# Rows of the second and third norm made by ScalarE instead of VectorE, and one value load moved up its queue

## The chip, the cores and the metric

The kernel runs on one core of a Trainium2 chip. The time is the device time of one execution in microseconds (us); what is compared is the median of several executions. Five engines of the core work side by side, each through its own list of instructions in order, and wait for each other by semaphores: TensorE (PE in the profile, its weight loads PEld), VectorE (DVE), ScalarE (ACT), GpSimd (POOL) and SyncE (SP), which here only issues transfers.

## The reference

Two transformer layers on x of 4 x 256 tokens by 512 numbers, four additions to x in turn, each of a function of the normalized x:

```python
x = x + _L0_xattn_ref(_layernorm(x, axis=-1), ctx_4096, ...)   # attention with a context, 32 heads
x = x + _L0_ffn_ref(_layernorm(x, axis=-1), ...)               # base product + router + 8 experts of rank 16
x = x + _L1_xattn_ref(_layernorm(x, axis=-1), ctx_4096, ...)   # attention, 32 heads, 64 context tokens per batch
x = x + _L1_ffn_ref(_layernorm(x, axis=-1), ...)               # gated feed-forward, 1792 hidden numbers
```

The norm is `(x - m) / sqrt(v + eps)` over the 512 numbers of a token.

## The kernel before

The 1024 tokens are eight tiles of 128 (tt = 0 to 7), two tiles to each of four batches (b = 0 to 3). Every float32 factor of a matrix product is split into a high part and the rest (hi and lo), and every product is three matmuls: hi by hi, lo by hi, hi by lo (`product`, lines 1765 to 1767).

The code of each engine is written out by hand in one list per engine; nothing is scheduled by a program. So an instruction that waits holds up everything that is written behind it on its engine.

The four norms are numbered q = 0 to 3. For a batch b of norm q the work goes through these helpers:

- `ln_stats` (VectorE, L1292 and L1295): mean and variance of two tiles, once the additions to x that they need are done (L1365 for q = 1, L1490 for q = 2).
- `ln_std` (ScalarE, L894): the square root, for which the Sqrt table must be loaded (`load_table`, L859, switches between Sqrt and Exp).
- `ln_scale` (VectorE, L1302): the reciprocal; for q = 3 also a `shift`, minus mean times reciprocal (L1305).
- the rows of xn, the normalized tokens: for q = 0 to 2 by `ln_apply` on VectorE (L1316), for q = 3 by `ln_rows` on ScalarE (L903). xn holds four tiles.
- `ln_T` (TensorE, L1806): four transposes for a tile into one PSUM bank (banks 2 and 3 in turn for q = 1; for q = 2 tiles 2 and 3 have banks 0 and 1). A bank is taken again only when `ln_lo` of the tile before in it is done.
- `ln_hi` (ScalarE, L910) and `ln_lo` (VectorE, L1323): the hi and lo part of the transposed tile, from the bank.

Around the second norm (q = 1) TensorE runs the last two steps of the first attention, then, in this order: `ln_T` of batch 0, the attention's last step, `ln_T` of batch 1, `router_lora` of tiles 0 and 1 (which waits for the split router weights, f0_weights(0), L1428 on VectorE), `ln_T` of batches 2 and 3, `router_lora` of tiles 2 to 7, and the base product of the feed-forward. ScalarE's list there is `ln_std(1, 0)`, `ln_std(1, 1)`, `ln_hi(1, 0)`, the router weights' hi part, `ln_std(1, 2)`, `ln_hi(1, 1)`, `ln_std(1, 3)`, the Exp table, two router results (L1017), `ln_hi(1, 2)` and `ln_hi(1, 3)`.

Around the third norm (q = 2) the tiles come out of the feed-forward's last sums, and then the second attention begins (`folded`, with semaphores a1). It is a list of 32 steps t with a lag between their parts: at step t TensorE multiplies keys with query weights for t, takes scores for s = t - 4, transposes probabilities for t - 5 (`probs_T`, L2013), and makes values for s (`values`: the value tile V1 by the output weights). GpSimd splits the query weights of each step (L752 to L763) and the output weights (L771, L773), and multiplies probabilities by the reciprocal row sum (L745); the transposes of step t wait for that of step t - 1. `values` of step 4 is the first, and waits for V1's first half, parity 0.

SP's list of the second attention (`step` in `folded_loads`): at each step the query weights (L574, waits for the split two steps ago), at some the keys (L579) and output weights (L588), and at steps with k % 4 = 2 the next values by four transfers (L596, L598).

Of the kernel before, what the change touches and what calls it, by code (L numbers as in the profile page):

```python
# [21 lines left out]
ACT = mybir.ActivationFunctionType  # L22
# [4 lines left out]
B, L, D = 4, 256, 512  # L27
S2 = 64
TOK = B * L
NT = TOK // P  # L30
# [14 lines left out]
KV0, KV1 = 4, 8  # L45
# [8 lines left out]
def wait(eng, sem, count):  # L54

    if isinstance(count, int) and count <= 0:
        return
    eng.wait_ge(sem, count)


def build(nc, x, ctxT, wq0, wk0, wv0, wo0, wbT, bb, rl, lbT, wq1T, wkv1, bkv, wo1, bo,
          gateT, upT, downT, gs, us, ds, out):
    with ExitStack() as ctx:
        def sb(name, shape, dt=F32):
            return ctx.enter_context(nc.sbuf_tensor(name, shape, dt))

        def sem(name):
            return ctx.enter_context(nc.semaphore(name))


        xres = sb("xres", [P, NT, D])
        xn = sb("xn", [P, 4, D])
# [15 lines left out]
        mv = sb("mv", [P, NT, 2])  # L88
        std = sb("std", [P, NT])
        rstd = sb("rstd", [P, NT])  # L90
        shift = sb("shift", [P, NT])
# [183 lines left out]
        ln_xn, ln_T_done, ln_shift = sem("ln_xn"), sem("ln_T"), sem("ln_shift")  # L275
# [130 lines left out]
        def _(sp):  # L406
# [155 lines left out]
            def folded_loads():  # L562

                a = a1
                wo_rows = wo1.rearrange("(g q j p) n -> g q p j n", q=2, j=2, p=P)
                wo_place = (wo_raw, kv_val)

                def step(i, k):
                    t = UNROLL * i + k
                    known = isinstance(t, int)  # L570
                    g = 2 * i + k // B
                    if not known or t < STEPS1:
                        wait(sp, a.wq_split[k % 2], 4 * i + k // 2)
                        sp.dma_start(wq_wide[:, k % 2, 0:D + 1], wq1T[t]).then_inc(a.wq_in[k % 2], 16)  # L574
                        if k % B == 0:

                            if not known or g >= 2:
                                sp.wait_ge(a.kw, 2 * GH * g - 2 * GH)
                            sp.dma_start(K1[:, :, k // B % 2, :].bitcast(F32),  # L579
                                         kscr1[g].rearrange("p z b k -> p z (b k)")).then_inc(a.k_in[k // B % 2], 16)  # L580
                    if k % B < 2 and (not known or 1 <= g <= KV1):

                        if known and t == B:
                            sp.wait_ge(f0_split, 3)
                        if known and t == B + 1:
                            sp.wait_ge(f0_hwT, 2)
                        wait(sp, a.wo_split[k % B], g - 1)
                        sp.dma_start(wo_place[k % B][:], wo_rows[g - 1, k % B]).then_inc(a.wo_in[k % B], 16)  # L588
                    if k % B == 2 and (not known or 1 <= g <= KV1):

                        if not known or g >= 3:
                            sp.wait_ge(a.vw, 8 * g - 14)
                        par = (k // B + 1) % 2
                        for z in range(2):
                            src = vscr1[g - 1, :, z].rearrange("p (m c) k -> p m c k", c=2)
                            sp.dma_start(V1[:, z, par, :, 0:2 * S2].bitcast(F32),  # L596
                                         src.rearrange("p m c k -> p m (c k)")).then_inc(a.v_in[par], 16)
                            sp.dma_start(V1[:, z, par, :, 2 * S2:3 * S2].bitcast(F32), src[:, :, 0, :]).then_inc(a.v_in[par], 16)  # L598

                sp.wait_ge(a0.wq_split[0], PAIRS)  # L600
                sp.wait_ge(a0.wq_split[1], PAIRS)
                sp.wait_ge(a0.wo_added, 2 * STEPS)
                for n in range(4):
                    sp.wait_ge(kv_stored[n], stored(len(kv_blocks), n))
                for t in range(UNROLL):
                    step(0, t)
                with sp.Fori(1, STEPS1 // UNROLL) as i:
                    for k in range(UNROLL):
                        step(i, k)
                for t in range(STEPS1, STEPS1 + B):  # L610
                    step(t // UNROLL, t % UNROLL)
# [237 lines left out]
        def _(act):  # L849
# [7 lines left out]
            def load_table(function):  # L857

                act.activation(table_out[:], eps[:, 0:1], function)  # L859
# [29 lines left out]
            def ln_std(q, b):  # L889

                act.wait_ge(ln_var, B * q + b + 1)
                if q == 0 and b == 0:
                    act.wait_ge(consts, 3)
                act.activation(std[:, TPB * b:TPB * b + TPB], mv[:, TPB * b:TPB * b + TPB, 1], ACT.Sqrt,  # L894
                               bias=eps[:, 0:1]).then_inc(ln_std_done, 1)

            def ln_rows(q, b):

                act.wait_ge(ln_shift, b + 1)
                for tt in range(TPB * b, TPB * b + TPB):  # L900
                    if tt >= 4:
                        act.wait_ge(ln_T_done, NT * q + tt - 3)
                    act.activation(xn[:, tt % 4, :], xres[:, tt, :], ACT.Identity, bias=shift[:, tt:tt + 1],  # L903
                                   scale=rstd[:, tt:tt + 1]).then_inc(ln_xn, 1)

            def ln_hi(q, b):

                for tt in range(TPB * b, TPB * b + TPB):
                    act.wait_ge(ln_T_done, NT * q + tt + 1)
                    act.activation(xnT_hi[:, :, tt * P:(tt + 1) * P],  # L910
                                   psLN[q][tt][:].rearrange("p (d t) -> p d t", d=DT), ACT.Copy).then_inc(ln_hi_done, 1)
# [90 lines left out]

            act.wait_ge(a0.pv, STEPS)
            ln_std(1, 0)
            ln_std(1, 1)
            ln_hi(1, 0)
            act.activation(rlw[:, 0, :], rl_raw[:], ACT.Copy).then_inc(f0_hi, 1)
            ln_std(1, 2)
            ln_hi(1, 1)
            ln_std(1, 3)  # L1010
            load_table(ACT.Exp)
            for tt in range(NT):
                if tt == 2:
# [14 lines left out]
                act.activation(hwT[:, 0, 512 * n:512 * n + 512], psT[n][:], ACT.Copy).then_inc(f0_hwT_hi, 1)  # L1028

            ln_std(2, 0)  # L1030
            ln_std(2, 1)
            ln_std(2, 2)
            ln_hi(2, 0)
            ln_std(2, 3)
            load_table(ACT.Exp)
            ln_hi(2, 1)
            ln_hi(2, 2)

            def folded():
# [214 lines left out]
        def _(dve):  # L1254
# [43 lines left out]
            def ln_scale(q, b):  # L1298

                dve.wait_ge(ln_std_done, B * q + b + 1)  # L1300
                cols = slice(TPB * b, TPB * b + TPB)
                dve.reciprocal(rstd[:, cols], std[:, cols]).then_inc(ln_rstd, 1)  # L1302
                if q == 3:
                    dve.wait_ge(ln_rstd, B * q + b + 1)
                    dve.scalar_tensor_tensor(shift[:, cols], mv[:, cols, 0], -1.0, rstd[:, cols], ALU.mult,  # L1305
                                             ALU.mult).then_inc(ln_shift, 1)

            def ln_apply(q, b):

                ln_scale(q, b)  # L1310
                dve.wait_ge(ln_rstd, B * q + b + 1)
                for tt in range(TPB * b, TPB * b + TPB):
                    if tt >= 4:
                        dve.wait_ge(ln_T_done, NT * q + tt - 3)
                    d0 = 1 if q == 2 else 0
                    dve.tensor_scalar(xn[:, tt % 4, d0:D], xres[:, tt, d0:D], mv[:, tt, 0:1], rstd[:, tt:tt + 1],  # L1316
                                      ALU.subtract, ALU.mult).then_inc(ln_xn, 1)

            def ln_lo(q, b):
# [28 lines left out]
            def attention():  # L1348
# [62 lines left out]
                for t in range(STEPS, STEPS + 7):  # L1411
                    step(t // UNROLL, t % UNROLL)

                    b = t - STEPS - 3
                    if b in (1, 2):
                        ln_apply(1, b - 1)
                    if b == 2:
                        ln_lo(1, 0)
                    if b >= 0:
                        ln_stats(1, b)  # L1420
                    if b == 2:
                        f0_weights(0)
# [5 lines left out]
                dve.tensor_tensor(dst[:, 1, :], src, dst[:, 0, :], ALU.subtract).then_inc(f0_split, 1)  # L1428

            attention()  # L1430
            ln_apply(1, 2)
            ln_lo(1, 1)
            ln_apply(1, 3)
            ln_lo(1, 2)
            ln_lo(1, 3)
            f0_weights(1)
# [50 lines left out]
            for b in range(B):  # L1487
                for tt in range(TPB * b, TPB * b + TPB):
                    dve.wait_ge(f0_sum, tt + 1)
                    dve.tensor_tensor(xres[:, tt, :], psKV[tt % 4][:], xres[:, tt, :], ALU.add).then_inc(f0_added, 1)  # L1490
                ln_stats(2, b)
                if b >= 2:
                    ln_lo(2, b - 2)
                ln_apply(2, b)
            ln_lo(2, 2)

            def folded():
# [791 lines left out]
```

## Time and profile before

| what | value |
|---|---|
| median of 3 executions | 1370.27 us (1369.78 to 1371.28) |
| the profiled execution's own time | 1367.06 us |
| its span, first to last instruction | 1365.3 us |
| TensorE matmul busy | 1321.0 us, 97% of the span |
| VectorE, ScalarE, GpSimd busy | 906.0, 734.3, 633.0 us (66, 54, 46%) |
| mean granted TensorE clock | 0.994 of full |

Line numbers (L1806) are those of the kernel before. Rows of a timeline give the start in us, the length in us, the engine, the line, the operation, out<-in, and in brackets the time for which the engine stood idle before it and who ended that. A length of a row "x2" is that of both together.

### The profile page before, as it was taken

The page shows a single profiled execution, that of the slowest core. Times are in us where ns is not written, and L with a number is a line of the kernel's source. Part 1 is how long each engine was busy: PE and PEld are TensorE (multiplying, and loading weights), DVE is VectorE, ACT ScalarE, POOL GpSimd, SP SyncE. Part 2 cuts the span into 40 slices and gives each one's busy share as a digit, 9 for nine tenths or more (in the row PEclk, how much of TensorE's full clock was granted, in tenths as well). Part 3 has the DMA queues.
Part 4 walks back from the last instruction along what each step waited for, and adds up shares of the span by engine and source line. Part 5 has one row for each costly group of instructions (what it writes and reads, how often), then busy time and mean ns, then how long its engine had stood idle before and what let it go on. Part 6 is the DMA issues. An engine that isn't in the chain of part 4 may idle for free. (4 is left out here: it accounts for less than half of the span.)

```text
span 1365.3 us, 24787 instructions
## 1 busy us (share of the span) xinstructions
PE 1321.0 (97%) x7320; PEld 1149.5 (84%) x7320; DVE 906.0 (66%) x1910; ACT 734.3 (54%) x1990; POOL 633.0 (46%) x944
## 2 busy tenths in 40 slices
PE   7989999999999999999999897999999998899999
PEld 6889888888888888888888687999999986688887
DVE  6436666666666666666666766777877777776675
ACT  6556545554554545455445334777777776644541
POOL 2204554445545445544454114866666522455442
PEclk9999999999999999999999999999999999999999
DMA  7783101211012101121000102322222110121101
GB/s 245 239 254 120 32 24 39 67 42 31 31 33 71 35 31 31 33 86 35 15 15 0 51 28 74 90 82 82 75 79 81 58 47 32 55 70 47 46 31 62
DMA packets 73277, 88.60 MB, mean 65 GB/s; under 512 B 14210, under 2 KB 44930, under 8 KB 73092
## 3 DMA queue, kind: packets, MB, share of 16 engines
q1 hardware_dynamic: 73220, 87.91, 20.5%
q8 instruction: 28, 0.46, 0.1%
q14 instruction: 29, 0.24, 0.1%
HBM read 71.10 MB, written 16.78 MB: 64 GB/s over the span
## 5 line engine op out<-in xcount | busy, mean ns | idle before, releaser
L1765 PE MATMUL bank<-arena 128*128 128x512 f32 (+2 forms) x1024 | 371.9, 363 | 6.3 <-issue 2.4
L1767 PE MATMUL bank<-arena 128*128 128x512 f32 (+2 forms) x1024 | 366.3, 358 | 0.0
L1766 PE MATMUL bank<-arena 128*128 128x512 f32 (+2 forms) x1024 | 365.5, 357 | 0.0
L1371 DVE TENSOR_REDUCE negmax<-bank 128x1 f32<-128x320 f32 x256 | 125.8, 491 | 215.4 <-PE bank L1767 215.4
L974 ACT ACTIVATE arena<-bank 128x384 fp32r<-128x384 f32 x256 | 126.1, 493 | 239.3 <-PE bank L1869 239.0
L1765 PEld LDWEIGHTS bank<-arena 128*128 128x128 f32 x1024 | 193.5, 189 | 44.3 <-issue 6.5
L711 POOL TENSOR_SCALAR prob<-prob,rinv 128x64 f32<-128x64 f32 x256 | 81.6, 319 | 321.0 <-DVE rinv L1402 321.0
L1766 PEld LDWEIGHTS bank<-arena 128*128 128x128 f32 x1024 | 193.7, 189 | 34.8
L1767 PEld LDWEIGHTS bank<-arena 128*128 128x128 f32 x1024 | 193.4, 189 | 26.3
L1765 PE MATMUL bank<-xnT_hi,arena 128*128 128x512 f32 x392 | 164.8, 420 | 6.0 <-DVE kv_val L1624 2.5
L1394 DVE TENSOR_TENSOR arena<-bank,arena 128x384 fp32r<-128x384 f32 x256 | 141.0, 551 | 23.9 <-ACT arena L974 23.9
L715 POOL TENSOR_SCALAR prob<-prob,rinv 128x320 f32<-128x320 f32 x256 | 136.6, 533 | 43.2 <-POOL prob L711 43.2
L1767 PE MATMUL bank<-xnT_lo,arena 128*128 128x512 f32 x392 | 154.7, 395 | 0.0
L1766 PE MATMUL bank<-xnT_hi,arena 128*128 128x512 f32 x392 | 154.6, 394 | 0.0
L982 ACT ACTIVATE prob<-bank,negmax 128x320 f32<-128x320 f32 x256 | 134.0, 523 | 3.7 <-DVE negmax L1371 3.6
L1869 PE MATMUL bank<-ident,prob 128*128 128x128 f32 x768 | 125.0, 271 | 0.0
L1765 PE MATMUL bank<-arena,xnT_hi 128*128 128x256 f32 (+1 forms) x384 | 114.6, 298 | 8.3 <-ACT kv_val L883 5.4
L1766 PE MATMUL bank<-arena,xnT_lo 128*128 128x256 f32 (+1 forms) x384 | 113.8, 296 | 0.0
L1767 PE MATMUL bank<-arena,xnT_hi 128*128 128x256 f32 (+1 forms) x384 | 113.8, 296 | 0.0
L1050 ACT ACTIVATE prob<-bank,negmax 128x64 f32<-128x64 f32 x256 | 76.5, 324 | 49.9 <-DVE negmax L1504 49.6
L1869 PEld LDWEIGHTS bank<-ident,prob 128*128 128x128 f32 x768 | 99.6, 141 | 1.8
L1064 ACT ACTIVATE arena<-bank 64x512 fp32r<-64x512 f32 x128 | 76.0, 594 | 29.8 <-PE bank L1767 27.5
(201 smaller groups left out, 2620.0 us busy)
## 6 DMA issues: line engine op xcount, KB each, us to landing
wo_raw<-wo SPq DMA_DIRECT2D x24, 512.0 KB, 3.5
wq_wide<-wq1T SPq DMA_DIRECT2D x32, 256.5 KB, 2.7
wq_wide<-wq SPq DMA_DIRECT2D x32, 256.0 KB, 2.7
vscr<-arena SPq DMA_DIRECT2D x24, 256.0 KB, 3.3
arena<-kscr SPq DMA_DIRECT2D x24, 256.0 KB, 3.4
kscr<-arena SPq DMA_DIRECT2D x8, 512.0 KB, 3.0
arena<-vscr SPq DMA_DIRECT2D x16, 256.0 KB, 3.2
kv_val<-wo SPq DMA_DIRECT2D x8, 512.0 KB, 3.6
```

Of the source, the lines that this page charges most:

```text
L711: pool.tensor_scalar(prob[:, r, keys:keys + S2], prob[:, r, keys - S2:keys], rinv[:, r, 0:1], 1.0, ALU.mult, ALU.mult).then_inc(a.norm, 1)
L715: pool.tensor_scalar(prob[:, r, 0:keys], prob[:, r, 0:keys], rinv[:, r, 0:1], 1.0, ALU.mult, ALU.mult).then_inc(a.norm, 1)
L974: act.activation(PT[:, 0, (k - 3) % 2, 0:nkt, u * P:(u + 1) * P], psT[u % 2][:, 0:nkt * P].rearrange("p (t q) -> p t q", t=nkt), ACT.Copy) ...
L982: act.activation(prob[:, r, 0:keys], psS[u % 2][:, 0:keys], ACT.Exp, bias=negmax[:, r, 0:1], accum_out=rowsum[:, r, 0:1]).then_inc(a.exp, 1)
L1050: act.activation(prob1[:, r, to * S2:to * S2 + S2], psS[u][:, h * S2:h * S2 + S2], ACT.Exp, bias=negmax[:, r, h:h + 1], accum_out=rowsum[: ...
L1064: act.activation(vw_place(0, k, hh, half), vw_banks(s)[hh][S2 * half:S2 * half + S2, :], ACT.Copy).then_inc(a.vw_hi, 1)
L1371: dve.tensor_reduce(negmax[:, r, 0:1], psS[u % 2][:, 0:keys], AX, ALU.max, negate=True).then_inc(a.negmax, 1)
L1394: dve.tensor_tensor(PT[:, 1, (k - 3) % 2, 0:nkt, cols], psT[u % 2][:, 0:nkt * P].rearrange("p (t q) -> p t q", t=nkt), PT[:, 0, (k - 3) % ...
L1765: pe.matmul(dst, wT[0], mv_[0], start=first, stop=False)
L1766: pe.matmul(dst, wT[1], mv_[0], start=False, stop=False)
L1767: return pe.matmul(dst, wT[0], mv_[1], start=False, stop=last)
L1869: last = pe.transpose(psT[u % 2][:, kt * P:(kt + 1) * P], prob[:, r, kt * P:(kt + 1) * P], ident[:])
```

## The change

It does two things. First, for the second and third norm VectorE no longer makes the rows of xn. `ln_scale` now also makes the shift for q = 1 and 2 (one small instruction more per batch), and `ln_rows` on ScalarE makes the rows as scale times input plus shift. Second, the first values V1 of the second attention are loaded in step 1 of SP's list, not in step 6.

```diff
-                    if k % B == 2 and (not known or 1 <= g <= KV1):
+                    if k % B == 2 and (not known or 2 <= g <= KV1) or known and t == 1:
+                        if known and t == 1:
+                            g = 1
...
-                        par = (k // B + 1) % 2
+                        par = 0 if known and t == 1 else (k // B + 1) % 2
...
             def ln_rows(q, b):
-                act.wait_ge(ln_shift, b + 1)
+                act.wait_ge(ln_shift, B * (q - 1) + b + 1)
+                if q == 2 and b == 0:
+                    act.wait_ge(ln_T_done, 2 * NT)
+                d0 = 1 if q == 2 else 0
                 for tt in range(TPB * b, TPB * b + TPB):
                     if tt >= 4:
                         act.wait_ge(ln_T_done, NT * q + tt - 3)
-                    act.activation(xn[:, tt % 4, :], xres[:, tt, :], ACT.Identity, bias=shift[:, tt:tt + 1],
+                    act.activation(xn[:, tt % 4, d0:D], xres[:, tt, d0:D], ACT.Identity, bias=shift[:, tt:tt + 1],
...
             ln_std(1, 0)
+            ln_rows(1, 0)
             ln_std(1, 1)
+            ln_rows(1, 1)
             ln_hi(1, 0)
             act.activation(rlw[:, 0, :], rl_raw[:], ACT.Copy).then_inc(f0_hi, 1)
             ln_std(1, 2)
+            ln_rows(1, 2)
             ln_hi(1, 1)
             ln_std(1, 3)
+            ln_rows(1, 3)
             load_table(ACT.Exp)
...
             ln_std(2, 0)
+            ln_rows(2, 0)
             ln_std(2, 1)
+            ln_rows(2, 1)
             ln_std(2, 2)
             ln_hi(2, 0)
+            ln_rows(2, 2)
             ln_std(2, 3)
             load_table(ACT.Exp)
             ln_hi(2, 1)
+            ln_rows(2, 3)
             ln_hi(2, 2)
...
-                if q == 3:
+                if q:
                     dve.wait_ge(ln_rstd, B * q + b + 1)
                     dve.scalar_tensor_tensor(shift[:, cols], mv[:, cols, 0], -1.0, rstd[:, cols], ALU.mult,
...
                     if b in (1, 2):
-                        ln_apply(1, b - 1)
+                        ln_scale(1, b - 1)
                     if b == 2:
                         ln_lo(1, 0)
...
-            ln_apply(1, 2)
+            ln_scale(1, 2)
             ln_lo(1, 1)
-            ln_apply(1, 3)
+            ln_scale(1, 3)
             ln_lo(1, 2)
...
                 if b >= 2:
                     ln_lo(2, b - 2)
-                ln_apply(2, b)
+                ln_scale(2, b)
             ln_lo(2, 2)
```

ScalarE's list at the second norm from `ln_std(1, 1)` on, before the change (mv is mean and variance, std the root, xnT_hi the hi part of `ln_hi`, arena<-rl_raw the router weights' hi part):

```order
L894 ACTIVATE std<-mv,eps 128x2 [waits ln_var]
L910 ACTIVATE xnT_hi<-bank 128x4x128 [waits ln_T] x2
L1007 ACTIVATE arena<-rl_raw 128x544
L894 ACTIVATE std<-mv,eps 128x2 [waits ln_var]
L910 ACTIVATE xnT_hi<-bank 128x4x128 [waits ln_T] x2
L894 ACTIVATE std<-mv,eps 128x2 [waits ln_var]
L859 ACT_TABLE_LOAD
```

The same place in the changed kernel up to the table load, where the lines are numbered anew (L896 is `ln_std`, L908 the rows, L915 `ln_hi`):

```order
L896 ACTIVATE std<-mv,eps 128x2 [waits ln_var]
L908 ACTIVATE xn<-xres,shift,rstd 128x512 [waits ln_shift]
L908 ACTIVATE xn<-xres,shift,rstd 128x512
L915 ACTIVATE xnT_hi<-bank 128x4x128 [waits ln_T] x2
L1014 ACTIVATE arena<-rl_raw 128x544
L896 ACTIVATE std<-mv,eps 128x2 [waits ln_var]
L908 ACTIVATE xn<-xres,shift,rstd 128x512 [waits ln_T,ln_shift]
L908 ACTIVATE xn<-xres,shift,rstd 128x512 [waits ln_T]
L915 ACTIVATE xnT_hi<-bank 128x4x128 [waits ln_T] x2
L896 ACTIVATE std<-mv,eps 128x2 [waits ln_var]
L908 ACTIVATE xn<-xres,shift,rstd 128x512 [waits ln_T,ln_shift]
L908 ACTIVATE xn<-xres,shift,rstd 128x512 [waits ln_T]
```

The rows of a batch now stand ahead of the hi parts of the batch before, and those of batch 3 ahead of the table load. At the third norm ScalarE's list before, from `ln_std(2, 3)` on (the four hi parts are those of tiles 2 to 5, arena<-bank is the first work of the second attention):

```order
L894 ACTIVATE std<-mv,eps 128x2 [waits ln_var]
L859 ACT_TABLE_LOAD
L859 ACTIVATE table_out<-eps 128x1
L910 ACTIVATE xnT_hi<-bank 128x4x128 [waits ln_T] x4
L1083 ACTIVATE arena<-bank 128x2x256 [waits a1_kw] x4
```

and in the changed kernel (L861 is the table load, L1096 the attention's work):

```order
L896 ACTIVATE std<-mv,eps 128x2 [waits ln_var]
L861 ACT_TABLE_LOAD
L861 ACTIVATE table_out<-eps 128x1
L915 ACTIVATE xnT_hi<-bank 128x4x128 [waits ln_T] x2
L908 ACTIVATE xn<-xres,shift,rstd 128x511 [waits ln_T,ln_shift]
L908 ACTIVATE xn<-xres,shift,rstd 128x511 [waits ln_T]
L915 ACTIVATE xnT_hi<-bank 128x4x128 [waits ln_T] x2
L1096 ACTIVATE arena<-bank 128x2x256 [waits a1_kw] x4
```

The rows of batch 3 have come between the hi parts of batch 1 and those of batch 2. SP's list at the start of the second attention, as a difference (vscr holds the values, wq1T the query weights):

```order
 L574 DMA wq_wide<-wq1T 128x513
+L598 DMA arena<-vscr 128x2x128
+L600 DMA arena<-vscr 128x2x64
+L598 DMA arena<-vscr 128x2x128
+L600 DMA arena<-vscr 128x2x64
 L574 DMA wq_wide<-wq1T 128x513 [waits a1_wq_split0]
 L574 DMA wq_wide<-wq1T 128x513 [waits a1_wq_split1]
```

The four transfers of V1 moved from behind the query weights of step 6 to behind those of step 1; they have no wait of their own.

## Rows read from the trace of the kernel before

**Rows 1.** The page, part 1: busy us (share of the span) x instructions.

```profile
PE 1321.0 (97%) x7320; PEld 1149.5 (84%) x7320; DVE 906.0 (66%) x1910; ACT 734.3 (54%) x1990; POOL 633.0 (46%) x944
```

**Rows 2.** Timeline of TensorE around the second norm.

```profile
774.16 1.11 PE L1806 MATMUL bank<-ident,xn 128*128 128x128 f32 x8 [0.81 <-DVE xn L1316]
775.03 0.48 PE L1765 MATMUL bank<-arena 128*128 128x512 f32 x1
...
779.23 1.22 PE L1806 MATMUL bank<-ident,xn 128*128 128x128 f32 x8 [1.22 <-DVE xnT_lo L1323]
781.76 0.58 PE L1765 MATMUL bank<-arena,xnT_hi 128*128 128x256 f32 x1 [1.30 <-DVE arena L1428]
...
788.23 1.23 PE L1806 MATMUL bank<-ident,xn 128*128 128x128 f32 x8 [1.07 <-DVE xnT_lo L1323]
789.21 0.36 PE L1765 MATMUL bank<-arena,xnT_hi 128*128 128x256 f32 x1
```

**Rows 3.** Timeline of VectorE around the second norm.

```profile
773.37 0.15 DVE L1302 RECIPROCAL rstd<-std 128x2 f32<-128x2 f32 x1
773.56 1.00 DVE L1316 TENSOR_SCALAR xn<-xres,mv,rstd 128x512 f32<-128x512 f32 x2
...
775.89 1.49 DVE L1365 TENSOR_TENSOR xres<-bank,xres 128x512 f32<-128x512 f32 x2
777.30 0.15 DVE L1302 RECIPROCAL rstd<-std 128x2 f32<-128x2 f32 x1
...
778.40 1.28 DVE L1323 TENSOR_TENSOR xnT_lo<-bank,xnT_hi 128x512 fp32r<-128x512 f32 x2
...
783.63 0.13 DVE L1302 RECIPROCAL rstd<-std 128x2 f32<-128x2 f32 x1
```

**Rows 4.** Timeline of ScalarE behind the second norm's last root.

```profile
784.06 1.28 ACT L859 ACT_TABLE_LOAD   x1
...
785.46 0.27 ACT L1017 ACTIVATE rl_out<-bank 128x136 f32<-128x136 f32 x1
```

**Rows 5.** Timeline of VectorE at the fourth norm, batch 1.

```profile
1130.85 0.16 DVE L1302 RECIPROCAL rstd<-std 128x2 f32<-128x2 f32 x1
...
1133.28 1.29 DVE L1323 TENSOR_TENSOR xnT_lo<-bank,xnT_hi 128x512 fp32r<-128x512 f32 x2 [1.46 <-ACT xnT_hi L910]
```

**Rows 6.** Timeline of ScalarE at the fourth norm, batch 1.

```profile
1131.24 1.52 ACT L903 ACTIVATE xn<-xres,shift,rstd 128x512 f32<-128x512 f32 x2 [1.08 <-DVE shift L1305]
1132.67 1.06 ACT L910 ACTIVATE xnT_hi<-bank 128x512 fp32r<-128x512 f32 x2
```

**Rows 7.** Busy us by stretch: length, PE, PEld, DVE, ACT, POOL, granted clock, DMA share, GB/s.

```profile
781.76:785.00 3.24, 3.24 (x15) 3.24 (x16) 3.20 (x9) 1.87 (x4) 0.00 (x0) 0.50 0.45 114
...
852.23:857.00 4.77, 4.77 (x21) 4.40 (x22) 3.19 (x6) 2.37 (x4) 4.69 (x4) 0.64 0.20 55
```

**Rows 8.** Timeline of TensorE, third norm to step 6 of the second attention.

```profile
838.64 1.33 PE L1806 MATMUL bank<-ident,xn 128*128 128x128 f32 x8 [3.91 <-DVE xnT_lo L1323]
...
852.23 0.47 PE L1765 MATMUL bank<-arena 128*128 128x512 f32 x1 [1.89 <-DMA arena<-vscr]
...
858.07 0.64 PE L2013 MATMUL bank<-ident,prob 128*128 128x128 f32 x4
...
865.33 0.47 PE L1765 MATMUL bank<-arena,cT_hi 128*128 128x512 f32 x1 [0.48 <-DVE arena L1522]
```

**Rows 9.** Timeline of VectorE at the third norm, batch 3.

```profile
836.70 0.15 DVE L1302 RECIPROCAL rstd<-std 128x2 f32<-128x2 f32 x1
...
837.81 1.28 DVE L1323 TENSOR_TENSOR xnT_lo<-bank,xnT_hi 128x512 fp32r<-128x512 f32 x2
```

**Rows 10.** Timeline of ScalarE at the third norm, hi parts of tiles 2 to 5.

```profile
834.89 2.04 ACT L910 ACTIVATE xnT_hi<-bank 128x512 fp32r<-128x512 f32 x4
```

**Rows 11.** Timeline of GpSimd, steps 4 to 6 of the second attention.

```profile
842.87 1.04 POOL L752 TENSOR_TENSOR wq_wide<-wq_wide 128x511 f32<-128x511 f32 x1 [3.13 <-PE bank L1767]
...
856.82 1.18 POOL L745 TENSOR_TENSOR prob<-prob,rinv 128x256 f32<-128x256 f32 x2
```

More of the change, by code:

```diff
@@ L1314, in ln_apply @@
                         dve.wait_ge(ln_T_done, NT * q + tt - 3)
-                    d0 = 1 if q == 2 else 0
-                    dve.tensor_scalar(xn[:, tt % 4, d0:D], xres[:, tt, d0:D], mv[:, tt, 0:1], rstd[:, tt:tt + 1],
+                    dve.tensor_scalar(xn[:, tt % 4, :], xres[:, tt, :], mv[:, tt, 0:1], rstd[:, tt:tt + 1],
                                       ALU.subtract, ALU.mult).then_inc(ln_xn, 1)
```

## Prediction

> **What bounds the kernel now.** I read the page first: TensorE is busy for 97% of the span [rows 1], so a change elsewhere counts only where TensorE stands idle. Then the waits of TensorE by stage, and at the two norms that change the timelines of each engine. Around the second norm TensorE stands idle four times, 0.81, 1.22, 1.30 and 1.07 us [rows 2]. The reader is to see that the first wait is for rows of xn, the second and fourth for a lo part on VectorE that frees a PSUM bank, the third for the split router weights, which stand behind the lo part on VectorE. At the third norm it waits 3.91 us for the lo part of batch 2, and then 1.89 us for the load of V1 [rows 8]. Behind such waits the granted clock is at the lower of its two levels: 0.50, that is 1.2 GHz, from 781.76 to 785.00 us, and 0.64 on average from 852.23 to 857.00 [rows 7].
>
> So the chain that counts at a norm runs in a circle: reciprocal (VectorE), rows, transposes (TensorE), hi (ScalarE), lo (VectorE), next transposes. Rows on VectorE come off VectorE's part of it, but hi and rows now share ScalarE's list, in the order in which they are written.
>
> **The change, step by step: second norm.** The fourth norm already makes its rows in the new way, so its rows give the prices, with the same Sqrt table. From the reciprocal's start to the rows' start takes 1131.24 - 1130.85 = 0.39 us (with the shift between), a pair of rows lasts 1.52 us, the next instruction of ScalarE starts 1132.67 - 1131.24 = 1.43 after the pair's start, and lo starts 1133.28 - 1132.67 = 0.61 after hi [rows 5, 6]. Where hi is written behind rows, lo so comes 0.39 + 1.43 + 0.61 = 2.43 us after the reciprocal.
>
> Batch 0: before, reciprocal at 773.37, second row ready at 773.56 + 1.00 = 774.56, and TensorE's next step at 775.03 [rows 2, 3], 0.47 later. Now the second row is ready at 773.37 + 0.39 + 1.52 = 775.28, the step starts at 775.75, 0.72 later.
>
> Batch 1: its reciprocal at 777.30 stands behind two additions which take 1.49 us [rows 3], where two operations of that size take 1.28 (the lo pair); the second waits for the first half of that same TensorE step. So it moves by 0.72 to 778.02. ScalarE's list has the rows of batch 1 ahead of the hi part of batch 0, which was free to go before. Lo of batch 0 comes at 778.02 + 2.43 = 780.45 instead of 778.40, 2.05 later. TensorE's transposes of batch 1 follow lo by 779.23 - 778.40 = 0.83: 781.28. The router weights and the first router product (781.76) move by the same 2.05, as does the reciprocal of batch 2, 783.63 to 785.68.
>
> Batch 2: hi of batch 1 now stands behind the rows of batch 2, so lo of batch 1 is at 785.68 + 2.43 = 788.11, and the reciprocal of batch 3 behind that lo pair, 1.28 later, at 789.39.
>
> Batch 3: rows, then 789.39 + 0.39 + 1.43 = 791.21 the table load, which was hidden and now follows them. It holds ScalarE for 785.46 - 784.06 = 1.40, then two router results of 0.27 [rows 4]: hi of batch 2 at 793.15, lo at 793.76, transposes of batch 3 at 794.59. The router product behind them comes 789.21 - 788.23 = 0.98 later [rows 2], at 795.57 instead of 789.21: **6.36 us** later. From there to the third norm TensorE runs nearly without a gap, so nothing hides it; the routing on VectorE and the base product both move with the router.
>
> Clock: the transposes of batch 2 end about 788.11 + 0.83 + 0.98 = 789.92, so TensorE stands idle for 4.7 us. Waits of 1.22 and 1.30 close together, with little work between, had the stretch of 3.24 us at 0.50 behind them [rows 2, 7], which costs half of it, 1.62. I take one more such stretch in the router products, with bounds of 0 and 3.2 (two). The old stretch in the first router products stays, under the new wait. Second norm: 6.36 + 1.62 = **8.0 us**.
>
> **Third norm.** The rows of batches 0 to 2 have slack, as TensorE comes to their transposes only between base products. In batch 3 hi of tiles 4 and 5, which went at once with the four of [rows 10], now stands behind the rows: reciprocal at 836.70, lo at 836.70 + 2.43 = 839.13 instead of 837.81 [rows 9]: **1.3 us** on TensorE's 3.91 us wait. The clock falls behind that wait as it did.
>
> **V1.** The load's wait goes: 1.89 us, and with it the slow stretch, 4.77 x (1 - 0.64) = 1.72: 3.6 us. What is late next is GpSimd: its normalization for the first probabilities runs from 856.82 to 858.00, and TensorE's transposes that need it start at 858.07 [rows 8, 11], without an idle time, but only 0.07 later. GpSimd has worked without a gap since 842.87, when it was released by TensorE's key product of step 2 [rows 11], which is ahead of V1 and does not move with it. So TensorE arrives 3.6 us early and waits there; the gain is 0.07 at most. The clock then falls behind this wait instead: + 1.62, less the wait of 0.48 at 865.33 [rows 8], which TensorE, later now, does not meet: **+1.1 us**, bounds -0.5 and +1.6. On SP the four transfers go past the waits of steps 2 to 6 (for split query weights, and for the feed-forward's weights and routing); they have none of their own, and behind them the query weights of step 2 wait for GpSimd anyway, so they delay nothing.
>
> The shifts, eight small operations of 0.2 us or so on VectorE, lie inside the 2.43. What VectorE saves, 1.00 us for a pair [rows 3], ends no wait, as its next work waits for ScalarE.
>
> **The price of the place.** By the rows a pair costs 1.52 on ScalarE against 1.00 on VectorE [rows 3, 6]. The Trainium skill, page "ScalarE: Activation LUTs", section "Rules for kernel authors", gives adds and multiplies to VectorE, not to ScalarE; that speaks against this change, by each operation's length. By that rule alone the sum would be eight pairs times 0.52, 4.2 us, an estimate; by the rows the order of ScalarE's list makes it more.
>
> **Sum.** 8.0 + 1.3 + 1.1 = 10.4 us. On the profiled execution's 1367.06 (span 1365.3 and 1.8 around it) that gives 1377.5. This execution was 3.2 us faster than the median shown, 1370.27; on the median it is 1380.7 us.
>
> **Rivals.**
> First, V1's gain stands: TensorE's arrival at 858.07 so soon behind GpSimd is chance, and GpSimd is early enough in the changed kernel. For it: no idle time is shown there; against it: 0.07 us is all the slack. Then 8.0 + 1.3 - 3.6 = +5.7: 1376.0.
> Second, on the other side, faster: VectorE's freed time counts and hi is not held. The waits 1.22, 1.30 and 1.07 and the slow stretch 1.62 go, and V1's 3.6: -8.8, 1361.5. It decides at hi of batch 0: if the rows of batch 1 were out before hi could go, hi would lose nothing. The transposes of batch 0 end at 775.75, so the reciprocal of batch 1 would have to start at 775.75 - 0.39 - 1.43 = 773.93, 4.1 us ahead of 778.02, and the additions before it wait for TensorE.
> Third, nothing to measure: only the first delay of 2.05 stands, later ones meet waits that were there, and V1 gains 3.6: 2.05 + 1.3 - 3.6 = -0.2, 1370.0. Against it: each batch's chain starts from the lo of the one before.
> Fourth, only the rows' length counts: eight pairs at 0.52, with no gain from V1: +4.2, 1374.4. Against it: three pairs of the third norm have slack, and the other five delay by their place in the list, not by their length alone.
>
> **Chances and range.** A measurement of this kernel tells 0.2% (2.7 us) from no change. My forecast 0.70 (1377.5 without any new slow stretch, 6.36 + 1.3 - 0.5, to 1382.3 with one more at the second norm), V1's gain stands 0.11, rows' length alone 0.06, nothing 0.06, faster 0.07. The range 1375.0 to 1383.0 holds the first two, 0.81. Faster 0.07, same 0.06, slower 0.87.
>
> **What would show it.** Right: TensorE idle for 2 to 3 us before the transposes of batch 1 and 4 to 5 us before those of batch 3 of the second norm, each ended by a lo part which follows a hi part behind rows; 5 us before those of batch 3 of the third; no wait for the load of V1, but one of about 3.5 us for GpSimd before L2013 of step 5. Wrong: if hi follows its transposes at once, or if GpSimd's normalization comes earlier against the key product of step 2, the first or the third term falls.

## The result, and the profile after

The changed kernel takes 1381.74 us, median of 4 executions (1381.21 to 1382.24), where the kernel before, run beside it, took 1370.78 (1369.78 to 1371.79): ratio 1.008, interval 1.0062 to 1.0097, 10.96 us slower. Its profiled execution took 1381.21, with a span of 1379.4 us.

Part 1 of the page after; against [rows 1] ScalarE gained 11 us, VectorE lost 4.5, TensorE is 6 us longer busy with as many instructions:

```profile
PE 1327.2 (96%) x7320; PEld 1156.4 (84%) x7320; DVE 901.5 (65%) x1902; ACT 745.5 (54%) x2006; POOL 632.8 (46%) x944
```

Lines are numbered anew: L1818 is the transposes of a norm (L1806 before), L1777 to L1779 the products (L1765 to L1767), L2025 the transposes of probabilities (L2013), L908 the rows, L915 the hi parts, L1335 the lo parts. TensorE's timeline after, from the second norm to step 6 of the second attention:

```profile
769.40 0.47 PE L1777 MATMUL bank<-arena 128*128 128x512 f32 x1 [1.52 <-issue]
...
778.21 1.36 PE L1818 MATMUL bank<-ident,xn 128*128 128x128 f32 x8 [1.26 <-ACT xn L908]
...
784.84 1.35 PE L1818 MATMUL bank<-ident,xn 128*128 128x128 f32 x8 [2.54 <-DVE xnT_lo L1335]
787.37 0.58 PE L1777 MATMUL bank<-arena,xnT_hi 128*128 128x256 f32 x1 [1.18 <-DVE arena L1440]
...
797.96 1.94 PE L1818 MATMUL bank<-ident,xn 128*128 128x128 f32 x8 [4.26 <-DVE xnT_lo L1335]
...
809.63 0.40 PE L1969 MATMUL bank<-brow,ones_r 128*128 128x512 f32 x1
...
851.76 1.94 PE L1818 MATMUL bank<-ident,xn 128*128 128x128 f32 x8 [5.26 <-DVE xnT_lo L1335]
859.70 0.39 PE L1777 MATMUL bank<-arena,xnT_hi 128*128 128x256 f32 x1 [1.41 <-DVE arena L1567]
...
871.57 1.12 PE L2025 MATMUL bank<-ident,prob 128*128 128x128 f32 x4 [3.04 <-POOL prob L747]
```

Against [rows 2]: the waits of 1.22 and 1.07 us before the transposes of batches 1 and 3 are now 2.54 and 4.26. Against [rows 8]: 3.91 at the third norm is now 5.26, the wait for V1's load is gone, and a wait of 3.04 for GpSimd stands where there was none.

These times can't be subtracted as they stand. The first row, a product with an idle time of 1.52 us ahead of it, lies ahead of every changed instruction and is in every trace; it stands at 769.40 here and at 765.82 before. The 3.58 us between them arose ahead of everything that was changed, and vary with the execution (last section). So all traces below are compared **from this landmark**. From it to the end of the span the kernel before took 599.48 us, the changed one 610.00: **+10.52 us** in the traces, beside the +10.96 of the medians.

ScalarE's timeline after, from the rows of batch 1 of the second norm on:

```profile
781.97 1.52 ACT L908 ACTIVATE xn<-xres,shift,rstd 128x512 f32<-128x512 f32 x2 [2.93 <-DVE shift L1318]
783.40 1.06 ACT L915 ACTIVATE xnT_hi<-bank 128x512 fp32r<-128x512 f32 x2
...
789.60 1.52 ACT L908 ACTIVATE xn<-xres,shift,rstd 128x512 f32<-128x512 f32 x2 [2.57 <-DVE shift L1318]
791.02 1.06 ACT L915 ACTIVATE xnT_hi<-bank 128x512 fp32r<-128x512 f32 x2
...
793.22 1.52 ACT L908 ACTIVATE xn<-xres,shift,rstd 128x512 f32<-128x512 f32 x2 [0.96 <-DVE shift L1318]
794.76 1.28 ACT L861 ACT_TABLE_LOAD   x1
...
796.49 1.08 ACT L915 ACTIVATE xnT_hi<-bank 128x512 fp32r<-128x512 f32 x2
```

Each hi pair starts when the rows ahead of it in the list are out, and the last one behind rows and table load. The transposes of batch 0 were done at 778.21 + 1.36 = 779.57; its hi parts came at 783.40, behind rows that had themselves waited 2.93 us for their shift. VectorE's timeline at the same place:

```profile
781.59 0.15 DVE L1315 RECIPROCAL rstd<-std 128x2 f32<-128x2 f32 x1
...
784.00 1.29 DVE L1335 TENSOR_TENSOR xnT_lo<-bank,xnT_hi 128x512 fp32r<-128x512 f32 x2 [2.06 <-ACT xnT_hi L915]
...
797.12 1.29 DVE L1335 TENSOR_TENSOR xnT_lo<-bank,xnT_hi 128x512 fp32r<-128x512 f32 x2 [3.93 <-ACT xnT_hi L915]
```

From the reciprocal to the lo part it is 784.00 - 781.59 = 2.41 us; the prediction took 2.43 from the fourth norm [rows 5, 6]. VectorE stands idle for 2.06 and 3.93 us: the work taken off it left a gap. Busy time by stretch after (columns as in [rows 7]):

```profile
798.00:802.00 4.00, 4.00 (x19) 4.00 (x20) 1.79 (x3) 1.19 (x2) 0.11 (x1) 0.50 0.21 66
...
851.76:856.00 4.24, 4.24 (x20) 4.24 (x21) 4.24 (x8) 3.17 (x7) 0.00 (x0) 0.50 0.82 238
871.50:876.00 4.50, 4.43 (x22) 4.22 (x23) 1.90 (x4) 2.72 (x9) 4.04 (x7) 0.66 0.01 2
```

Behind the two longest waits the granted clock is at its lower level, 0.50, that is 1.2 GHz, and behind the one for GpSimd it is there for most of the stretch.

### The profile page after: what moved, and what is told of

The parts are those of the page before. It is cut to its first block and busy times, and to the rows that moved or that the text cites. A ratio compares the mean times of both kernels' runs of the same rounds, so it can differ in the third digit from the quotient of the medians.

```text
span 1379.4 us, 24796 instructions
## 1 busy us (share of the span) xinstructions
PE 1327.2 (96%) x7320; PEld 1156.4 (84%) x7320; DVE 901.5 (65%) x1902; ACT 745.5 (54%) x2006; POOL 632.8 (46%) x944
## 5 line engine op out<-in xcount | busy, mean ns | idle before, releaser
L1777 PE MATMUL bank<-arena 128*128 128x512 f32 (+2 forms) x1024 | 372.6, 364 | 4.4 <-issue 2.4
L1779 PE MATMUL bank<-arena 128*128 128x512 f32 (+2 forms) x1024 | 366.7, 358 | 0.0
L1777 PEld LDWEIGHTS bank<-arena 128*128 128x128 f32 x1024 | 194.3, 190 | 42.0 <-issue 4.3
L1779 PEld LDWEIGHTS bank<-arena 128*128 128x128 f32 x1024 | 193.9, 189 | 26.3
L1777 PE MATMUL bank<-xnT_hi,arena 128*128 128x512 f32 x392 | 165.0, 421 | 6.0 <-DVE kv_val L1636 2.5
L1779 PE MATMUL bank<-xnT_lo,arena 128*128 128x512 f32 x392 | 154.7, 395 | 0.0
L1777 PE MATMUL bank<-arena,xnT_hi 128*128 128x256 f32 (+1 forms) x384 | 115.7, 301 | 7.8 <-ACT kv_val L885 5.1
L1779 PE MATMUL bank<-arena,xnT_hi 128*128 128x256 f32 (+1 forms) x384 | 114.7, 299 | 0.0
```

The costliest lines, as they stand in the source:

```text
L1777: pe.matmul(dst, wT[0], mv_[0], start=first, stop=False)
L1779: return pe.matmul(dst, wT[0], mv_[1], start=False, stop=last)
```

## The experiments

All were run beside the kernel before, in three groups: beside e1 to e4 it took 1369.35 us (22 executions), beside e5 to e8 1369.85 (35), beside e9 and e10 1369.77 (21). In the table wo is the first output weights of the second attention. "Trace" is the difference from the landmark to the end of the span, in the one profiled execution.

| kernel | median, us | ratio, interval | trace, us |
|---|---|---|---|
| after | 1381.74 | 1.0080, 1.0062 to 1.0097 | +10.52 |
| e1 V1 early alone | 1370.82 | 1.0002, 0.9993 to 1.0011 | +2.46 |
| e2 rows alone | 1378.25 | 1.0065, 1.0052 to 1.0078 | +9.44 |
| e3 after, with hi ahead of rows | 1374.01 | 1.0031, 1.0020 to 1.0043 | +4.40 |
| e4 e3, with the table load later | 1373.10 | 1.0027, 1.0017 to 1.0036 | +0.80 |
| e5 V1 and wo early | 1369.72 | 1.0001, 0.9991 to 1.0010 | +0.03 |
| e6 wo early alone | 1370.12 | 1.0002, 0.9993 to 1.0011 | +0.60 |
| e7 e4, with wo early | 1368.58 | 0.9995, 0.9986 to 1.0005 | -0.84 |
| e8 e4, run once more | 1371.87 | 1.0013, 1.0003 to 1.0023 | +4.36 |
| e9 e4, GpSimd's split waits | 1370.69 | 1.0005, 0.9996 to 1.0014 | +1.94 |
| e10 e7, GpSimd's split waits | 1368.96 | 0.9993, 0.9984 to 1.0002 | -0.28 |

**e1: the kernel before, with the edit of V1's load alone.**

```diff
-                    if k % B == 2 and (not known or 1 <= g <= KV1):
+                    if k % B == 2 and (not known or 2 <= g <= KV1) or known and t == 1:
```

> The kernel before with V1's load moved to step 1 and nothing else. Theory (GpSimd holds the transposes of step 5, whose probabilities it normalizes 15 us after TensorE's key product of step 2, whatever V1 does): the wait of 1.89 us for V1 goes, a wait of about 3.6 us for GpSimd comes ahead of the transposes of step 5, and a stretch at half clock follows it: +1.1 us against before, between -0.5 and +1.6. Rival (the load was the limit and its wait is gained): -3.6 us, and no new wait.

No gain of 3.6 us: 1.0002. TensorE's timeline of e1 at the first probabilities:

```profile
864.05 1.11 PE L2015 MATMUL bank<-ident,prob 128*128 128x128 f32 x4 [2.97 <-POOL prob L747]
```

V1's wait of 1.89 is gone, and GpSimd's normalization ends the wait of 2.97 that stands there now. Of the trace's +2.46, 1.33 had arisen ahead of the third norm, where nothing was changed: the first router products ran longer at the lower clock in this execution (granted clock 0.72 from 790.0 to 793.8 us, where before had 1.00 from 785.0 to 788.2).

**e2: the changed kernel, with V1's load back in step 6** (the lines of e1 the other way round).

> The changed kernel with V1's load back in step 6: only the rows of the second and third norm move to ScalarE. Theory (hi parts stand behind rows in ScalarE's list): +9.3 us against before, at most +9.9, with the wait for V1 back at about 1.9 us and none for GpSimd. Rival (V1's early load gives its 3.6 us in the changed kernel): 3.6 us slower than the changed kernel, so +14.6. Rival (the rows' length alone): +4.2.

1.0065, 8.9 us: the rows carry most of the cost. TensorE's timeline of e2 at steps 4 and 5:

```profile
862.47 0.47 PE L1775 MATMUL bank<-arena 128*128 128x512 f32 x1 [1.48 <-DMA arena<-vscr]
...
868.39 0.66 PE L2023 MATMUL bank<-ident,prob 128*128 128x128 f32 x4 [1.42 <-POOL prob L745]
```

I had not expected the second wait. It is not that GpSimd is late here. Its normalization in GpSimd's timeline of e2:

```profile
867.16 1.19 POOL L745 TENSOR_TENSOR prob<-prob,rinv 128x256 f32<-128x256 f32 x2
```

From the product that waits for V1 to the normalization it is 867.16 - 862.47 = 4.69 us, before 856.82 - 852.23 = 4.59 [rows 8, 11]. TensorE was quicker: the stretch behind V1's wait, 0.64 before [rows 7], had the full clock in e2, as its busy time by stretch shows:

```profile
862.47:867.24 4.77, 4.50 (x30) 4.03 (x30) 3.73 (x7) 2.37 (x4) 4.69 (x4) 1.00 0.20 55
```

So GpSimd takes back not only V1's wait but also what the clock gives behind it.

**e3: the changed kernel, with hi parts ahead of the rows of the next batch**, in both norms; the table load stays behind the last rows.

```diff
             ln_std(1, 1)
-            ln_rows(1, 1)
             ln_hi(1, 0)
             act.activation(rlw[:, 0, :], rl_raw[:], ACT.Copy).then_inc(f0_hi, 1)
+            ln_rows(1, 1)
             ln_std(1, 2)
-            ln_rows(1, 2)
             ln_hi(1, 1)
             ln_std(1, 3)
+            ln_rows(1, 2)
             ln_rows(1, 3)
...
             ln_hi(2, 1)
-            ln_rows(2, 3)
             ln_hi(2, 2)
+            ln_rows(2, 3)
```

> The changed kernel with ScalarE's list in another order: at the second norm the hi part of batch 0 and the router weights' hi part ahead of the rows of batch 1, the hi part of batch 1 and the root of batch 3 ahead of the rows of batch 2; at the third the hi part of batch 2 ahead of the rows of batch 3. The same rows on the same engine. Theory (order): the two delays of 2.05 us and of the reciprocal of batch 2 go, the table load behind the last rows stays ahead of the hi part of batch 2, which is 2.0 us later than before; third norm 0.6 us earlier than before; V1 as in the changed kernel. +2.5 us against before, +4.1 if the clock falls behind the wait of batch 3. Rival (the rows' length on ScalarE, wherever they stand in the list): no better than +8 us.

1374.01 against 1381.74 of after: the same rows in another place cost less than half as much. TensorE's timeline of e3:

```profile
779.86 1.36 PE L1818 MATMUL bank<-ident,xn 128*128 128x128 f32 x8 [0.54 <-ACT xn L908]
...
791.54 1.94 PE L1818 MATMUL bank<-ident,xn 128*128 128x128 f32 x8 [4.84 <-DVE xnT_lo L1335]
...
842.66 1.97 PE L1818 MATMUL bank<-ident,xn 128*128 128x128 f32 x8 [3.26 <-ACT xn L908]
```

The wait of batch 1 falls to 0.54 (2.54 after, 1.22 before), that of the third norm to 3.26 (5.26 after, 3.91 before). Batch 3 of the second norm still waits 4.84, for the hi part behind the table load; 0.87 of this is a held shift, which e8 below explains.

**e4: e3, with the table load behind the sixth router result.**

```diff
             ln_rows(1, 3)
-            load_table(ACT.Exp)
...
+                if tt == 5:
+                    load_table(ACT.Exp)
```

> As the kernel with hi parts first, and the Exp table of the second norm loaded behind the sixth router result, not behind the last rows. Theory (order): the hi part of batch 2 is at most 0.3 us later than before, so +0.8 us against before, all of it from V1's move. If only the table load counted, and not the order of hi and rows, this would have to be far better than the kernel with hi first, by over 4 us; by the theory it is better by 1.7, or 3.3 if the clock falls there.

TensorE's timeline of e4 in the second norm:

```profile
789.54 0.63 PE L1819 MATMUL bank<-ident,xn 128*128 128x128 f32 x4 [2.45 <-DVE xnT_lo L1336]
...
799.12 0.39 PE L1970 MATMUL bank<-brow,ones_r 128*128 128x512 f32 x1
```

The wait falls from 4.84 to 2.45, and the trace is +0.80, as expected. Not all of the 2.39 is the table load: the shift was not held in this execution, and where it was, in e8, the wait is 3.30, so the load's place is worth 1.5 us. And this execution, 1368.87, was the shortest of nine; the median, 3.7 us above before, is not what the terms give. **e8 is the same kernel once more:**

> The kernel with hi parts first and the table load late, once more, for a second trace: the first trace was of its quickest execution, 1368.87 us, and the median was 1373.1. Theory (the clock): between the start of the second norm and the end it shows the same waits and one or two more stretches at half clock, each worth 1.6 us, behind waits that had none in the first trace. Rival (the waits themselves vary): another wait of TensorE that is longer by 1 us or more.

Its median was +2.0, and its profile fell on its longest execution, 1375.33, with a trace of +4.36. The first difference is in VectorE's timeline of e8, at the shift of batch 3:

```profile
788.80 0.16 DVE L1316 RECIPROCAL rstd<-std 128x2 f32<-128x2 f32 x1
789.00 1.01 DVE L1319 SCALAR_TENSOR_TENSOR shift<-mv,rstd 128x2 f32<-128x2 f32 x1
```

An operation of 0.16 us lasts 1.01. GpSimd's timeline of e8 shows what it ran into, the first subtraction of the query weights' split:

```profile
788.95 1.04 POOL L754 TENSOR_TENSOR wq_wide<-wq_wide 128x511 f32<-128x511 f32 x1 [24.17 <-issue]
```

It started 0.05 earlier and ended at 788.95 + 1.04 = 789.99; the shift ended at 789.00 + 1.01 = 790.01. In e3 and e7 the shift lasted 1.03 and 1.02 and ended with that subtraction too; in e4 both started at 786.13, and the shift took 0.16. So the rows of batch 3, and with them hi, lo and TensorE, came some 0.85 later in e8: its wait before the last transposes is 3.30, not 2.45.

```profile
793.25 1.94 PE L1819 MATMUL bank<-ident,xn 128*128 128x128 f32 x8 [3.30 <-DVE xnT_lo L1336]
```

The larger part of what e8's trace has more than e4's, 3.56 us, is the clock: from those transposes to the first base product (805.11) e8 took 11.86, e4 9.58, which is 2.28 more.

**e9: e4, with GpSimd's first subtraction behind the last shift.**

```diff
+                        if known and t == 0:
+                            pool.wait_ge(ln_shift, B)
                         settled(pool)
                         pool.tensor_tensor(wq_raw[:, j, 1:D], ...
```

> Kernel e4 (hi parts ahead of rows, table load late), with one wait more: GpSimd's first split of query weights, a subtraction with two inputs, waits for the last shift of the second norm. Theory: in the traces of e3, e7 and e8 the shift of batch 3 on VectorE lasted 1.03, 1.02 and 1.01 us instead of 0.16, and ended with GpSimd's subtraction (788.95 + 1.04 = 789.99 against 789.00 + 1.01 = 790.01 in e8); in e4, the fastest of its executions, it started at the same moment as the subtraction (786.13) and was not held. The hold makes the rows of batch 3 and the router start about 0.85 later, and lengthens TensorE's wait from 2.45 to 3.30, behind which the clock fell in e8. Then here the shift lasts 0.16 always, the wait before the last transposes is 2.4 to 2.5, the trace is +0.8 us against before from the common landmark, and the median some 0.8 above before (0 to 1.8). Rival: the half clock behind the wait comes by chance, whatever the hold; then the median stays 2 to 3.7 above before, as e4 and e8 had it.

VectorE's timeline of e9, the shift of batch 3:

```profile
787.00 0.16 DVE L1321 SCALAR_TENSOR_TENSOR shift<-mv,rstd 128x2 f32<-128x2 f32 x1
```

And TensorE's:

```profile
790.40 1.94 PE L1821 MATMUL bank<-ident,xn 128*128 128x128 f32 x8 [2.45 <-DVE xnT_lo L1338]
...
801.29 0.40 PE L1972 MATMUL bank<-brow,ones_r 128*128 128x512 f32 x1
```

The shift is short, the wait 2.45, and the median 1370.69 is 0.9 us above before, where the theory had 0.8. Yet the trace, +1.94, is 1.1 above its forecast, and the rival, that the clock falls by chance, stands too: the transposes come 790.40 - 767.68 = 22.72 us behind the landmark, the same as in e4 (789.54 - 766.82), but from there to the first base product e9 took 10.89, e4 9.58 (799.12 - 789.54). The clock fell in e9 behind the same wait behind which it stayed up in e4. The 4 us from those transposes on, in e4:

```profile
789.54:793.54 4.00, 4.00 (x33) 3.82 (x34) 1.74 (x3) 2.50 (x4) 3.30 (x6) 1.00 0.23 66
```

and in e9:

```profile
790.40:794.40 4.00, 4.00 (x22) 4.00 (x23) 1.84 (x3) 1.21 (x3) 3.60 (x6) 0.61 0.26 66
```

So both act: the held shift, 0.85 us, is removed by order; the clock differs from one execution to the next. That the median gains by the removal is not shown: e9's interval overlaps that of e8.

**e5 and e6: what is next behind V1.** GpSimd's normalization stands behind its split of the first output weights. In e5 these (wo) are loaded and split three steps sooner, with V1 early; in e6 with V1 late.

```diff
+                    if known and t == B - 1:
+                        sp.wait_ge(f0_split, 3)
+                        sp.dma_start(wo_raw[:], wo_rows[0, 0]).then_inc(a.wo_in[0], 16)
...
-                    g = 2 * i + k // B - 1
+                    early = known and t == B - 1
+                    g = 0 if early else 2 * i + k // B - 1
```

> The kernel before with V1's load in step 1, and the first output weights loaded and split by GpSimd in step 3, not in step 4: GpSimd stood idle there for 3.1 us, and the split's 3.5 us was in its way from TensorE's key product of step 2 to the normalization that the transposes of step 5 wait for. Theory (GpSimd's chain was the limit behind V1): the normalization ends 3.1 us earlier, both waits go, and no slow stretch follows: -3.1 us against before, between -2.0 and -3.6. Rival (V1's move has no value here, whatever GpSimd does): as with V1's load alone, 0 to +1.5.

> The kernel before with only the first output weights' load and split in step 3; V1's load stays in step 6. Theory (two limits side by side, V1 and GpSimd): TensorE still waits about 1.9 us for V1 and comes to the transposes of step 5 as before; 0 us, within 0.5. Rival (GpSimd alone is the limit): about -3 us, as with both.

e6 shows no effect, with V1's wait of 2.01 in place. e5 missed: 1.0001. TensorE's timeline of e5:

```profile
856.63 0.65 PE L2018 MATMUL bank<-ident,prob 128*128 128x128 f32 x4 [0.27 <-POOL prob L749]
862.81 0.60 PE L2018 MATMUL bank<-ident,prob 128*128 128x128 f32 x4
865.31 0.57 PE L1770 MATMUL bank<-arena,cT_hi 128*128 128x512 f32 x1 [1.90 <-DVE arena L1527]
```

The transposes of step 5 did come 3.0 us earlier: 856.63 - 767.39 = 89.24 behind the landmark, where before has 858.07 - 765.82 = 92.25. All of it was given back by step 7 (107.98 against 108.01): the wait of 0.48 at the end of step 6 [rows 8] became 1.90, and the clock behind it fell (0.57 over the next 4 us). VectorE's timeline of e5 has the next limit:

```profile
854.19 2.84 DVE L1527 TENSOR_TENSOR arena<-bank,arena 64x512 fp32r<-64x512 f32 x4
857.06 0.76 DVE L1509 TENSOR_REDUCE negmax<-bank 128x4 f32<-128x256 f32 x2
...
862.32 2.84 DVE L1527 TENSOR_TENSOR arena<-bank,arena 64x512 fp32r<-64x512 f32 x4
```

The lo parts of step 4's values stand ahead of the maxima of step 5, these ahead of ScalarE's exponentials, and those ahead of the values' hi and lo parts for which TensorE waits. Three limits lie within 4 us: the load, GpSimd, then VectorE and ScalarE in turn. The third is read from the traces; no run here moves it.

**e7 and e10: the best of all parts.** e7 is e4 with wo early, e10 is e9 with wo early.

> The changed kernel with the hi parts ahead of the rows, the table load late, and the first output weights in step 3. By the terms: second norm +0.3, third -0.6, V1 with GpSimd's chain shortened -3.1, so -3.4 us against before inside a trace. The median of the kernel with hi first and the table late stood 2.9 us above its terms; if the same holds here, -0.5. Rival (the rows' length on ScalarE is a cost of its own): +1 or more.

> Kernel e7 (e4 with the first output weights loaded and split three steps sooner), with the same wait for the last shift ahead of GpSimd's first split. e7 gained 0.84 us in its trace and had the shift held by 0.86. Theory: without the hold the trace is 1.0 to 1.7 us shorter than before's and the median 1 to 2 us below before's. Rival: the hold is swallowed by what follows, and the median stays where e7 had it, 0 to 1 below before's.

0.9995 and 0.9993, both with an interval that holds 1: nothing here is shown to beat the kernel before. Removing the held shift gave e10 no more than e7 had; its trace, -0.28, has the last transposes 22.72 us behind the landmark and then 11.13 to the base product, where e4 had 9.58. TensorE's wait for VectorE in step 6 is in e10 too:

```profile
868.80 0.47 PE L1783 MATMUL bank<-arena,cT_hi 128*128 128x512 f32 x1 [1.67 <-DVE arena L1540]
```

## Why the prediction was right, and where it was off

It forecast +10.4 us; the traces have +10.52 and the medians +10.96, inside the range. By its steps, each from the landmark:

- **Second norm, order of ScalarE's list: 6.36 forecast, 6.15 measured.** The last transposes are 797.96 - 769.40 = 28.56 us behind the landmark, before 788.23 - 765.82 = 22.41. At batch 1 it is 2.03, forecast 2.05. That the place is what costs is shown by e3, e4 and e8: with the same rows on the same engine, hi first and the table later, the last transposes come at 22.72, and at 23.59 with the shift held.
- **Its slow stretch: 1.62 forecast, 2.08 measured.** From those transposes to the first base product 809.63 - 797.96 = 11.67, before 9.59. The mechanism holds, but e4 and e9 show that behind one and the same wait it is 0 or 1.3: a forecast can only give it as a range.
- **Third norm, hi behind rows: 1.3 forecast, 1.31 measured** (42.13 from the base product to the last transposes, before 40.82); e3 takes it away, and 0.7 more.
- **"The clock falls behind that wait as it did" failed.** It fell sooner: the transposes took 1.94 us instead of 1.33, and the scores of step 4 came 0.81 later. The longer wait need not be the reason: e1 and e6, whose third norm is that of the kernel before, have the 1.94 behind a wait of 3.92 and 3.91. TensorE's timeline of e1:

```profile
844.22 1.94 PE L1808 MATMUL bank<-ident,xn 128*128 128x128 f32 x8 [3.92 <-DVE xnT_lo L1325]
```

So the 1.33 of the one trace before was one outcome of several, and a forecast from it needed a range. About half of the 0.81 reached the end, since the wait for GpSimd, which was released 0.41 later by this, took in the rest: step 5 is 9.92 later, GpSimd's release 9.95.
- **V1: the mechanism held, the term was too large.** The gain of 3.6 is not there (e1), and GpSimd's normalization ends the wait that stands in its place, 3.04 for some 3.5 forecast. GpSimd's timeline after has the release, by the key product, and that normalization:

```profile
856.40 1.04 POOL L754 TENSOR_TENSOR wq_wide<-wq_wide 128x511 f32<-128x511 f32 x1 [5.08 <-PE bank L1779]
...
870.32 1.19 POOL L747 TENSOR_TENSOR prob<-prob,rinv 128x256 f32<-128x256 f32 x2
```

From the one to the other it is 13.92 us, before 856.82 - 842.87 = 13.95 [rows 11]: it moves with TensorE's key product, not with V1. Behind it the clock cost 1.34 (1.62 forecast), and without the wait of 0.48 step 7 came 0.69 sooner: +0.65 where the sum had 1.14. Whether V1's move costs anything at all is not settled: e1 has +0.3 us by its ratio, with an interval from -1.0 to +1.5, and its medians lie 1.5 apart. At step 7 the changed kernel is (887.98 - 769.40) - 108.01 = 10.57 us behind, at the end of the span 10.52: nothing later adds to it.

That the total is so near is partly luck. Against the forecast the second norm was 0.2 more, the clock at the third 0.4 more and V1 0.5 less, and these cancel; and e4 and e9 show that the clock alone can move such a sum by more than 1 us in one execution. As a time, 1381.74 is 1.0 above the 1380.7 worked out from the median; the 1377.5 worked out from the one profiled execution is 4.2 too low, as that execution was a quick one.

What stays open is what decides, behind a wait of 2.45 us, whether the clock falls. The Trainium skill, page "TensorE: Matmul & The Clock Gate", section "What's actually happening", says that the throttle's watch on activity runs freely and does not start with the kernel, so that the place where the clock changes varies between executions. That agrees with e4 and e9, 1.00 and 0.61 behind the same wait; no run here shows the watch itself.

Of the rivals, "V1's gain stands" fell with e1, "faster" and "nothing" with the result. "Only the rows' length counts" gave +4.2: the changed kernel has more, and e9, with as many and as long rows, has +0.9.

## What to carry to other kernels

Work that goes to another engine enters that engine's list, and there the place counts for more than the length: what other engines wait for goes ahead of it, and a table load not in front of it. Before a wait's length is counted as a gain, look for what ends just behind it; here there were two more limits within 4 us. Compare traces from a common instruction, not from their start, and take the clock of one trace as one outcome of several.

## What was unexpected of the hardware

A tiny operation of VectorE with two inputs in SBUF can be held by one of GpSimd: the shift, 0.16 us, lasted 1.01 to 1.03 in e3, e7 and e8, until the end of a subtraction that GpSimd had begun 0.02 to 0.05 us earlier, and 0.16 again in e9 and e10, where GpSimd began 0.39 later. The Trainium skill, page "GPSIMD Engine Reference", section "1. Specifications", has the two engines share their interfaces to SBUF, with contention for VectorE's instructions with two SBUF inputs; these traces agree. In e4, where both started at 786.13, the shift was not held. The other surprise is the start-up: the landmark, ahead of every changed instruction, stands between 765.82 (before) and 770.06 (e1), and those 4.2 us are already there at one product 85 us into the span (84.53 before, 88.76 in e1).
